# A row-maximum pass moved ahead among the chunks of a gated MLP

**Trace summary.** The page is one execution under the profiler, slowest core; times in us unless marked ns, Lnnn a source line. Parts: engine busy times, 40 slices in busy tenths (PEclk is TensorE's granted clock), DMA queues, the critical chain, the costliest instruction groups (busy, mean ns, idle before and its releaser), DMA issues.

```text
span 1121.3 us, 22327 instructions
## 1 busy us (share of the span) xinstructions
PE 1006.8 (90%) x7426; PEld 850.9 (76%) x7426; DVE 752.4 (67%) x1711; ACT 553.2 (49%) x1144; POOL 193.1 (17%) x250
## 2 busy tenths in 40 slices
PE   5586789999999999999999999999999999997964
PEld 4245659697988879796979888797979788885952
DVE  4645547686777767776767677777867677776552
ACT  3154354655555454646555554646465545545430
POOL 1421601021120202010111202020201112020210
PEclk9578999999999999999999999999999999999995
DMA  8974622030404021120404040211304040300000
GB/s 292 296 294 133 250 91 66 22 113 2 133 1 127 5 91 41 49 83 6 126 1 132 1 122 10 81 51 39 93 1 132 1 132 1 113 11 10 11 19 9
DMA packets 78049, 89.45 MB, mean 80 GB/s; under 512 B 18672, under 2 KB 64640, under 8 KB 75392
## 3 DMA queue, kind: packets, MB, share of 16 engines
q1 hardware_dynamic: 72368, 63.86, 19.0%
q0 software_dynamic: 2304, 16.78, 4.1%
q10 hardware_dynamic: 3344, 8.39, 2.2%
HBM read 63.14 MB, written 25.31 MB: 79 GB/s over the span
## 4 chain that ended last, share of the span: by engine, by line
PE 69%; DVE 12%; DMA 6%; issue 5%; ACT 4%; SPq 2%; POOL 1%; DVEq 0%; ACTq 0%; POOLq 0%
PE bank L639 15%; PE bank L594 15%; PE bank L555 8%; PE bank L608 5%; PE bank L539 5%; PE bank L565 5%; PE bank L573 3%; DMA q_stack<-few_rows 3%; PE bank L500 2%; PE bank L671 2%; PE bank L657 2%; PE bank L677 1%; DVE den_x L1151 1%; DVE den_x L1153 1%; DVE o_norm L1155 1%
## 5 line engine op out<-in xcount | busy, mean ns | idle before, releaser
L1120 DVE TENSOR_REDUCE neg_max<-bank 128x2 f32<-128x512 f32 x256 | 164.8, 684 | 18.7 <-PE bank L539 18.7
L457 POOL TENSOR_TENSOR act_lo<-act_f,act_hi 128x256 fp32r<-128x256 f32 x128 | 94.4, 738 | 423.7 <-ACT act_hi L907 423.6
L865 ACT ACTIVATE probs<-bank 128x512 f32<-128x512 f32 x256 | 138.4, 593 | 57.1 <-PE bank L555 56.7
L901 ACT ACTIVATE silu_g<-bank 128x256 f32<-128x256 f32 x128 | 49.1, 384 | 183.5 <-PE bank L594 183.3
L555 PE MATMUL bank<-q_stack,k_stack 128*128 128x256 f32 x512 | 106.4, 324 | 9.6 <-DMA q_stack<-few_rows 6.4
L555 PEld LDWEIGHTS bank<-q_stack,k_stack 128*128 128x128 f32 x512 | 75.1, 195 | 50.0 <-ACT probs L865 30.9
L639 PE MATMUL bank<-up_hi,h_hi 128*128 128x256 f32 x512 | 108.0, 292 | 1.7 <-DVE y L1093 1.0
L944 ACT ACTIVATE gelu_g<-bank,r 128x256 f32<-128x256 f32 x128 | 60.7, 474 | 95.7 <-PE bank L639 94.8
L594 PE MATMUL bank<-h_hi,gh_hi 128*128 128x256 f32 x512 | 103.6, 284 | 4.6 <-DVE h_lo L1181 4.6
L594 PE MATMUL bank<-h_lo,gh_hi 128*128 128x256 f32 x512 | 103.4, 284 | 0.0
L639 PE MATMUL bank<-up_lo,h_hi 128*128 128x256 f32 x512 | 102.9, 282 | 0.0
(11 more groups left out here) (158 smaller groups left out, 2127.4 us busy)
## 6 DMA issues: line engine op xcount, KB each, us to landing
hyper<-w_hyper POOLq DMA_DIRECT2D x16, 1024.0 KB, 7.0
q_stack<-q_dram SPq DMA_DIRECT2D x96, 128.0 KB
k_stack<-k_dram SPq DMA_DIRECT2D x96, 128.0 KB
q_dram<-probs SPq DMA_DIRECT2D x16, 512.0 KB, 2.8
k_dram<-probs SPq DMA_DIRECT2D x16, 512.0 KB, 3.6
x_res<-xT SPq DMA_DIRECT2D x16, 256.0 KB, 2.8
out<-xc SPq DMA_DIRECT2D x16, 256.0 KB, 2.5
x_in<-xT SPq DMA_DIRECT2D x15, 256.0 KB, 2.8
```

The costliest lines, as they stand in the source:

```text
L457: pool.tensor_tensor(act_lo[:, c % 3, :], act_f[:, c % 2, :], act_hi[:, c % 3, :].bitcast(F32), ALU.subtract).then_inc(g_lo.sem, 1)
L865: act.activation(probs[:, h % SLOTS], halves(h % 2), ACT.Exp, scale=float(H / D) ** 0.5).then_inc(s_exp.sem, 1)
L1120: dve.tensor_reduce(neg_max[:, qt, :, pair:pair + 1].rearrange("p a o -> p (a o)"), halves(n % 3), AX_X, ALU.max, negate=True).then_inc(ma ...
```

**Timings so far.**

| engine | busy us | share of the span |
|---|---|---|
| TensorE matmul (PE) | 1006.8 | 90% |
| TensorE weight load (PEld) | 850.9 | 76% |
| VectorE (DVE) | 752.4 | 67% |
| ScalarE (ACT) | 553.2 | 49% |
| GpSimd (POOL) | 193.1 | 17% |

**Reference program.**

```python
# layer 0: adaptive RMS norm, attention with 16 heads, then a SwiGLU of 1024 hidden features
x = x + a_alpha * attention(ada_rmsnorm(x, t))       # softmax(scale * q @ k.T) @ v, per head
x = x + f_alpha * ((silu(h @ gate_w.T) * (h @ hidden_w.T)) @ out_w.T + out_b)   # h = ada_rmsnorm(x, t)
# layer 1: RMS norm, GELU-gated product, its rows rounded to 8 bits, ternary down product
y = round8(val * gelu(gate)) @ ternary(down_w).T + x
# layer 2: an adapter with weights made from the condition of the sequence
x = x + relu(x @ Wd_b.T + bd) @ Wu_b.T + bu
# layer 3: layer norm, plus tanh of a projected condition
out = (layernorm(x) + tanh_bias) * weight + bias
```

**Patch.** Chunk 0 now makes three score products (0, 1, 2), and each later chunk c the products 2c + 1 and 2c + 2, up to chunk 6. The last one, 15, follows the output products inside chunk 6. VectorE takes the maxima in the same order, and maximum 15 ahead of the gating product of chunk 7. The turn stands directly behind the gate products of chunk 7, ahead of output block 5. ScalarE copies the turned rows ahead of the last rounding of the gated product (`act_high` of chunk 7). No instruction is added or taken away.

```diff
@@ -289,6 +289,10 @@
             run(Batch(NB - 1), Batch(NB - 2), Batch(NB - 3), None)
             run(None, Batch(NB - 1), Batch(NB - 2), None)
             run(None, None, Batch(NB - 1), None)
+
+        def maxima(c):
+
+            return range(0, 3) if c == 0 else range(2 * c + 1, 2 * c + 3)
 
         def starts(b):
 
@@ -718,10 +722,10 @@
                             q_turn(g, 0)
                         if g and c == 6:
                             q_turn(g, 1)
-                        if a and c < FC:
-                            max_scores(a, 2 * c)
-                            max_scores(a, 2 * c + 1)
-                        if a and c == FC:
+                        if a and c < FC - 1:
+                            for n in maxima(c):
+                                max_scores(a, n)
+                        if a and c == FC - 1:
                             if starts(a):
                                 pe.wait_ge(small_in.sem, 16 * 6)
                             max_turn(a)
@@ -731,6 +735,8 @@
                             norm_a(nxt)
                         if f and c >= 2:
                             ffn_out(f, c - 2)
+                        if a and c == FC - 2:
+                            max_scores(a, 15)
                         if starts(a) and c in (7, 9):
                             hyper_product(c // 2 - 1)
                         if starts(f) and c in RUN1:
@@ -993,12 +999,12 @@
                             square_a(nxt)
                         if f and c == 2:
                             bias_x1(f)
+                        if a and c == FC:
+                            max_row_out(a)
                         if f and c >= 1:
                             act_high(f, c - 1)
                         if starts(f) and c in RUN1:
                             hyper_out_piece(8 + RUN1.index(c))
-                    if a:
-                        max_row_out(a)
                     act.preload_act_table_set("natural_log_exp_and_others")
                     if nxt:
                         guess_a(nxt)
@@ -1315,14 +1321,13 @@
                         dve.wait_ge(consts.sem, 6)
                         dve.wait_ge(ternary.sem, TERNARY)
                     for c in range(FC):
-                        if f and c < FC - 1:
+                        if a and c == FC - 1:
+                            row_max(a, 15)
+                        if f:
                             gated(f, c)
-                        if a:
-                            row_max(a, 2 * c)
-                        if f and c == FC - 1:
-                            gated(f, c)
-                        if a:
-                            row_max(a, 2 * c + 1)
+                        if a and c < FC - 1:
+                            for n in maxima(c):
+                                row_max(a, n)
                         if g and 1 <= c <= 4:
                             quantise[c - 1](g, 1)
                         if g and c == 2:
```

**After the run.** Change in run time: -1.6%.

The changed kernel takes 1106.16 us, the median of four runs (1104.41 to 1107.78), against 1128.19 us (1118.12 to 1128.39) for the kernel before in the same comparison. The ratio is 0.9841 with a 95% interval of 0.9811 to 0.9871, which is 17.9 us less, between 14.6 and 21.3 us (0.0159, 0.0129 and 0.0189 of 1128.19). The two medians lie 22.0 us apart: three of the four runs before took about 1128 us, one 1118.12 us. The profiled execution took 1107.24 us, with a span of 1105.4 us against 1121.3 us.

A forecast was written before the change was run, and what follows sets the result against it. TensorE was taken to bound the kernel where the change acts; two shrinking waits were to give 0.9 to 1.25 us a run, taken as 1.1, so 15 x 1.1 = 16.5 us less: 1112 us, between 1107 and 1118 us.

The forecast's parts named there:

- the wait ahead of the turn: TensorE idle 0.78 us before the turn until VectorE ends the last maximum; claimed to fall away.
- the second wait: TensorE about 0.15 to 0.3 us short of work before the second scores; claimed to fall away or nearly so.
- the output block of 0.7 us: Output block 5 on TensorE, formerly ahead of the turn; claimed to cover 0.7 us more of the way of the maxima.
- the way from the turn to the scores: Turn and copy, 0.77 us in the queue, 1.99 us of DMA; second scores claimed to start 3.75 us after the turn.
- The size of the step: Gain in one run with attention and SwiGLU together: 0.9 to 1.25 us, taken as 1.1, over fifteen runs 16.5 us.
- the upper bound of 1.25 us: Top of the 0.9 to 1.25 us gain forecast for a run, all on the chain.
- VectorE's lag: One more maximum, about 0.64 us, ahead of chunk 1's gating product; lag stays until chunk 6, with 0.98 us of slack.
- number 10: Score product 10, which waits for maximum 7; that maximum was expected only about 0.1 us early.
- the stall of over 1.2 us: Strongest counter-case: VectorE's lag stalls score products or gate banks over 1.2 us each run; time ends near 1132 us.

**Why the prediction was right about the cause and short on the size.**

The maxima of a sequence reach the second score products by a chain over four engines: VectorE reduces the last score product, TensorE turns the maxima into rows (the turn), ScalarE copies these rows out of PSUM (the copy), and two DMAs write them into `q_stack`. The second scores (the scores below) then start.

**Main cause: two waits of TensorE shrank to nothing or nearly so, which gives 0.94 us and 0.32 us of the 1.31 us that one run of the loop became shorter.** TensorE and ScalarE before the change:

```profile
505.39 0.28 PE L608 MATMUL bank<-act_hi,fo_lo 128*128 128x256 f32 x1
505.51 0.28 PE L608 MATMUL bank<-act_lo,fo_hi 128*128 128x256 f32 x1
...
506.99 0.37 ACT L857 ACTIVATE few_rows<-bank 16x256 fp32r<-16x256 f32 x1 [0.63 <-PE bank L545]
```

Before, the last output product ahead of the turn started at 505.51 us and took a slot of 0.12 us (the distance from the one ahead of it), and the turn started at 506.57 us: 0.94 us lost, of which the profile lists 0.78 us as idle. After, the turn follows the gate products without a gap. The block of the down product stood 1.19 us ahead of the scores before, and stands 0.87 us ahead after. The rest, 0.05 us, is in the small blocks between. The other two waits of TensorE in the loop, 11.3 and 6.5 us over twelve runs, stayed the same, so nothing behind the scores took the gain back.

- **That the wait ahead of the turn would go: right.** The prediction had the last maximum done 0.4 us before the turn; it is done 0.48 us before it. With only this maximum taken behind the last gating product again, TensorE waited 1.53 us at the turn, one run of the loop took 62.21 us instead of 60.64 us, and the kernel 1128.58 us.
- **That the early turn covers the second wait: half the reason.** The prediction credited the output block of 0.7 us that now stands behind the turn. The copy's place is needed too. With the turn early and the copy behind the last rounding, one run of the loop took 61.27 us; with both late 61.25 us; with the copy early and the turn late 61.00 us; with both early 60.64 us. The early turn is worth nothing while the copy stands behind the last rounding, which waits for the last gating product: in that order the turn started at 501.11 us, the last rounding at 502.19 us, and the copy behind it at 502.51 us.
- **That the way from the turn to the scores is fixed at 3.75 us: wrong, at no cost to the forecast.** It took 4.10 us after the change. The copy starts 0.78 us after the turn instead of 0.42 us, since ScalarE is still at the last silu and the rounding before the last one (500.57 to 501.26 us) when the early turn is done; from the copy to the scores it took 3.33 us before and 3.32 us after. So about half of the 0.7 us that the output block covers was lost again, and what was left was just enough: the second wait shrank to about 0.07 us, where the prediction's own terms would have left 0.4 us and more to spare. That this did not show in the time is luck.
- **The size of the step: 1.1 us taken, 1.31 us measured.** The term that was sized wrong is the idle time. The prediction took 0.78 us for the turn as listed, and 0.15 to 0.3 us for the scores. These add up to 0.93 to 1.08 us; the upper bound of 1.25 us has no term behind it. The listed idle time starts at the modelled end of the last product, which lies behind its slot; counted from start to start the first wait was 0.94 us, and the second gave back 0.32 us. So 15 runs gave 19.7 us where 16.5 us were forecast.
- **The time: 1112 us forecast, 1106.16 us measured, 0.84 us below the range of 1107 to 1118 us.** The ratio of 0.9841 means 17.9 us, close to the 16.5 us forecast, but the forecast was counted down from 1128.26 us, which is near the top of the sixteen runs of the kernel before (1117.9 to 1129.3 us, median 1123.39 us). The range left too little room for that scatter.
- **That VectorE's lag does no harm: right.** VectorE carries the third maximum of chunk 0 with it until chunk 6, where 0.86 us of slack are left (0.98 before). The second score product of chunk 4 (number 10) was expected to find its bank free only 0.1 us early; the maximum it waits for ended at about 491.86 us, half of the pair that starts at 491.22 us, and product 10 is the second of the two from 491.87 us, which puts its start some 0.24 us behind that end. No wait shows there, so the stall of over 1.2 us that was feared did not come.

The Trainium skill, "Perfetto Trace Analysis", section "Optimization Strategy", says to find the gaps on the engine whose performance one optimizes and to see which instruction's semaphore ends them. The trace agrees: the gap of 0.78 us recurred in each of the twelve runs and went when its releaser, the last maximum, came earlier. The same section says that a gap that repeats can mean that there is not enough room for the next tile; here no buffer was added and the gap went all the same, by order alone.

The Trainium skill, "DMA: Bandwidth & Descriptors", section "Rules for kernel authors", advises to issue a DMA early and wait late, so that its fixed cost overlaps with compute. The trace agrees in part: from the first issue to the scores it takes 2.93 us before and after, and the 0.32 us of the second wait came from the work that now stands beside it.

**What to carry to other kernels.**

When a short chain over several engines (a reduction, a turn, a copy, a DMA) feeds the bound engine, move all its links forward together: each engine here held its own link behind whatever the program gave it first. All three moved together gave 1.31 us for each run of the loop; with one of them put back, the loop was longer than that by 0.36 us (the turn), 0.63 us (the copy) or 1.57 us (the last maximum, more than the whole gain). Look, on each engine, for the instruction just ahead of the link that needs something late; here it was a rounding and a gating product, both waiting for the last gate chunk. Judge such a change by the period of the loop in the trace, from start to start, which held to 0.1 us within each trace here, while whole times of one kernel scattered by 11 us.

**What had not been expected.**

**The way of the maxima and TensorE now tie.** From the queue's first issue to the scores it takes 2.93 or 2.94 us in the kernel before, in the change, and with either or both of turn and copy put back. Only where the last maximum came late, so that TensorE had its work still ahead, it took 3.14 us (508.79 to 511.93 us), and there the down block started 0.80 us ahead of the scores, not 0.87 us. The maxima were there in time, so 0.80 us is what TensorE needs when it waits for nothing. So, by this reading, the change left about 0.07 us of the second wait, and the profile does not list it as idle: a tie that the waits do not show.

**The start and the end differ from trace to trace, whatever the order in the loop.** The fourth turn starts between 256.11 and 259.17 us in the six traces, and the first gate product between 100.36 and 103.61 us, with no order in it by kernel. The stretch from the last turn to the end took 119.92 us in the change and 114.75 us with the turn late. What differs there is the clock granted to TensorE. The stretch from about 60 us behind the last turn on, in the change and with the turn late (us, busy time of each engine, granted clock, DMA share, GB/s):

```profile
1045.00:1105.00 60.00, 37.09 (x204) 28.62 (x204) 23.28 (x55) 13.40 (x24) 8.70 (x12) 0.75 0.04 13
```

```profile
1049.00:1103.00 54.00, 31.42 (x204) 25.10 (x204) 23.24 (x54) 13.04 (x23) 8.34 (x12) 0.88 0.05 15
```

The same 204 products took 37.09 us at a mean granted clock of 0.75 and 31.42 us at 0.88. Read in steps of 2 us, the clock is at 1.00 (2.4 GHz) or 0.50 (1.2 GHz) but for the steps in which it changes: in the change at 0.50 for some 4 us around 1059 us and again from about 1078 us to the end, with the turn late only from about 1080 to 1086 us and in the last 6 us. In the loop before it the clock is 1.00, and TensorE is busy for 708.35 of 727.70 us; here the pipeline drains, and TensorE was busy for 37.09 of 60 us, waiting for other engines in between. So the end is 5.2 us shorter in the trace with the turn late, and this is why its single execution, at 1105.67 us, is no slower than the change, although 12 runs of its loop are 4.35 us longer. Why the clock came out so differently in the drain is open. The whole times of the sixteen runs of the kernel before fit this: the two fastest, at 1117.90 and 1118.44 us, had mean granted clocks of 0.965 and 0.966, the slowest, at 1129.30 us, 0.951. In which stretch of these runs the clock fell is not shown.
